# A graph layer over an 8192 x 8192 adjacency matrix: TensorE instead of VectorE turns the blocks of the first five row blocks, and four blocks are kept for later

## The diff under test

- In row blocks 0 to 4 every half block that is to be turned (19 blocks, 38 half blocks, 76 pieces) is a piece of the new kind "P": it is loaded as whole rows by SyncE, summed as an "N" piece is, and turned by TensorE with transposes of 128 x 128, 16 for a piece. Four transposes fill one of three PSUM banks (a group); ScalarE copies the even groups and VectorE the odd ones into the buffer of the turned half block. TensorE's program sets one matmul of an earlier half block between two groups. A slot of the ring is free again when it is summed and turned. Row blocks 5 to 7 keep kind "C" for all they turn.
- `HELD`: for K = 0 to 3 the block (K, K+1) is turned in the first reading too, kept in SBUF, and multiplied once the scale of row block K+1 is known. The second reading has 48 half blocks instead of 56.
- The rows of a piece keep their natural order: VectorE's transpose reads and writes with a stride of 8 elements where it read and wrote runs of 32, and the masks for the degrees are simpler.
- The room of the second held pair is later that of the turned weights, so those are loaded from row block 5 on, where it was row block 2.
- Six "N" pieces lead each row block where it was two. ScalarE's unused output of the sums goes to SBUF, not to PSUM.
- In the second reading the normalisation of a tile moves from VectorE to ScalarE, and the store of the slice weights from GpSimd's queue to SyncE's.

```diff
-HELD = ()
+HELD = (0, 1, 2, 3)
+LEAD = 6
+LAG = 1
+GROUPS = NW
+def by_columns(K):
+    return (0, 0, 0, 0, 0, 6, 7, 8)[K]

 # the order of TensorE's work
+    def flip(self, u):
+        u.flip0 = self.flips
+        self.flips += GROUPS
+        now = self.waiting.pop(0) if self.waiting else None
+        w = 0
+        for i in range(GROUPS):
+            self.items.append(("flip", u, i))
+            if now is not None and i >= 1:
+                self.matmul(now, w)
+                w += 1
+        if now is not None:
+            self.matmul(now, w)

 # plan_readings, for each row block K
-        for item in sums[:2] + spread(below + keep, sums[2:]) + [("C", h, K) for h in range(2)]:
+        for item in sums[:LEAD] + spread(keep + below, sums[LEAD:]) + [("C", h, K) for h in range(2)]:
...
-            u = Unit(K, h, J, J == 0, J == last, (2 * K + h) % 4)
+            u = Unit(K, h, J, J == 0, J == last, (2 * K + h) % 4, "C" if J < by_columns(K) else "P")
...
+            order.free(u.buf_before)
+            if u.kind == "P":
+                order.flip(u)
+            if J < K:
+                order.waiting.append(u)
+                order.waiting += carried
...
+            if u.kind == "C":
+                while len(order.waiting) > 1:
+                    order.contract()

 # SyncE: load of a piece that isn't "C"
-                    sp.wait_ge(piece_v, p.prev + 1)
-                    sp.wait_ge(piece_a, p.prev + 1)
+                    sp.wait_ge(piece_v, p.prev.n + 1)
+                    sp.wait_ge(piece_a, p.prev.n + 1)
+                    if p.prev.kind == "P":
+                        sp.wait_ge(flipped, piece_flipped(p.prev))

 # TensorE
+            def flip(u, i):
+                g = u.flip0 + i
+                p = u.pieces[i // (GROUPS // 2)]
+                if i % (GROUPS // 2) == 0:
+                    pe.wait_ge(a_in[p.slot], p.landed)
+                    if p.J == p.K:
+                        pe.wait_ge(diag_done, 4 * p.K + 2 * p.h + p.r + 1)
+                if g >= 3:
+                    pe.wait_ge((copied_a, copied_v)[(g - 3) % 2], (g - 3) // 2 + 1)
+                elif g == 2:
+                    pe.wait_ge(c_copied, 1)
+                w0 = 2 * (i % (GROUPS // 2))
+                for w in range(2):
+                    for t in range(2):
+                        src = raw[:, p.slot, t * BK:(t + 1) * BK].rearrange("p (c w) -> p w c", w=NW)[:, w0 + w, :]
+                        at = (2 * w + t) * P
+                        ins = pe.transpose(flip_bank(g)[:, at:at + P], src, ident[:, :])
+                ins.then_inc(flipped, 1)

 # ScalarE (VectorE has the same for the odd groups, with tensor_copy and copied_v)
+            def copy_flip():
+                _, u, i = flips.pop(0)
+                act.wait_ge(flipped, u.flip0 + i + 1)
+                to, bank = flip_copy(u, i)
+                act.activation(to, bank, ACT.Copy).then_inc(copied_a, 1)
+            def copy_flips(now):               # called behind each piece's sums
+                for more in (4, 0):
+                    if len(flips) > more and flips[more][1].pieces[flips[more][2] // (GROUPS // 2)].n + LAG <= now:
+                        copy_flip()

 # VectorE: the transpose of a "C" piece
-                dve.transpose(columns(u)[:, :, p.r * PR:(p.r + 1) * PR].rearrange("p w (u q) -> p u w q", q=Q),
-                              raw[:, p.slot, :].rearrange("p (u w q) -> p u w q", u=UP, q=Q)).then_inc(piece_v, 1)
+                dve.transpose(columns(u)[:, :, p.r * PR:(p.r + 1) * PR].rearrange("p w (q u) -> p u w q", u=UP),
+                              raw[:, p.slot, :].rearrange("p (u q w) -> p u w q", u=UP, w=NW)).then_inc(piece_v, 1)

 # GpSimd: rows of a "C" piece
-                    src = bass.AP(at.tensor, at.offset, [[64 * N, 8], [N, 32], [1, WC]])
+                    src = bass.AP(at.tensor, at.offset, [[32 * N, 8], [N, 32], [1, WC]])

 # second reading: GpSimd's store goes to SyncE, VectorE's normalisation to ScalarE
-                    if q < LATE:
-                        pool.dma_start(sw_dram[q * P:(q + 1) * P, :], sw[:, q % 2, :]).then_inc(sw_out[q % 2], 16)
+            def store_sw(q):
+                wait_step(sp, sw_done, "weights", q)
+                sp.dma_start(sw_dram[q * P:(q + 1) * P, :], sw[:, q % 2, :]).then_inc(sw_out[q % 2], 16)
-                    dve.tensor_scalar(xn[:, q % XN, :], src, mean, inv, ALU.subtract, ALU.mult).then_inc(xa_done, 1)
+                    act.activation(xn[:, q % XN, :], x1[:, q, :], ACT.Identity, scale=rstd[:, q:q + 1],
+                                   bias=shift[:, q:q + 1]).then_inc(xa_done, 1)
```

More of the change, by code:

```diff
@@ L83, in piece @@
         slot = self.n % SLOTS
-        count = self.count[kind]
+        count = self.count["C" if kind == "C" else "N"]
         count[slot] = count.get(slot, 0) + (64 if kind == "C" else 16)
         p = Piece(self.n, slot, self.held.get(slot), count[slot], kind, K, h, r, J, unit)
-        self.held[slot] = self.n
+        self.held[slot] = p
         self.n += 1
@@ L91, in unit, with __init__, matmul, contract @@
     def unit(self, u):
-        pieces = [self.piece("C", u.K, u.h, r, u.J, u) for r in range(2)]
-        u.ready = pieces[-1].n + 1
-        return u, pieces
+        u.pieces = [self.piece(u.kind, u.K, u.h, r, u.J, u) for r in range(2)]
+        u.ready = u.pieces[-1].n + 1
+        return u, u.pieces
+class TensorOrder:
+    def __init__(self):
+        self.items, self.waiting, self.m, self.flips = [], [], 0, 0
+    def matmul(self, u, w):
+        self.items.append(("matmul", u, w))
+        if w == NW - 1:
+            u.m, u.end = self.m, len(self.items)
+            self.m += 1
+    def contract(self):
+        u = self.waiting.pop(0)
+        for w in range(NW):
+            self.matmul(u, w)
+    def free(self, u):
+        while u is not None and u.m is None:
+            self.contract()
+    def flip(self, u):
[10 more added lines that the diff above has]
+            self.matmul(now, w)
+    def degrees(self, K):
+        self.items.append(("degrees", K, len(self.items)))
 def plan_readings(blocks, ring):
-    first, second, order = [], [], []
+    first, second, order = [], [], TensorOrder()
     buf_user, seq = {}, 0
-    held = {}
+    carried = []
+    held_before = []
+    def take(u, buf):
+        u.buf = buf
+        u.buf_before = buf_user.get(buf)
+        buf_user[buf] = u
     for K in range(blocks):
-        skip = K + 1 if K in HELD else K
         last = K + 1 if K in HELD else K
-        sums = [("N", h, r, J) for J in range(skip + 1, blocks) for h in range(2) for r in range(2)]
+        sums = [("N", h, r, J) for J in range(last + 1, blocks) for h in range(2) for r in range(2)]
         below = [("C", h, J) for J in range(K) for h in range(2)]
         keep = [("H", h, K + 1) for h in range(2)] if K in HELD else []
-        row, diagonal = [], []
-        for item in sums[:2] + spread(below + keep, sums[2:]) + [("C", h, K) for h in range(2)]:
+        row, diagonal, held = [], [], []
+        for item in sums[:LEAD] + spread(keep + below, sums[LEAD:]) + [("C", h, K) for h in range(2)]:
             if item[0] == "N":
@@ L116, in plan_readings @@
             kind, h, J = item
-            u = Unit(K, h, J, J == 0, J == last, (2 * K + h) % 4)
+            u = Unit(K, h, J, J == 0, J == last, (2 * K + h) % 4, "C" if J < by_columns(K) else "P")
             row.append(ring.unit(u))
             if kind == "H":
-                u.buf = ("held", h)
-                held.setdefault(K, []).append(u)
+                take(u, ("held", K % 2, h))
+                held.append(u)
             else:
-                u.buf = ("turned", seq % TURNED)
+                take(u, ("turned", seq % TURNED))
                 seq += 1
[L125 to L130, removed]
-        first.append(row)
[L132 to L142, removed]
+            order.free(u.buf_before)
[4 more added lines that the diff above has]
+                order.waiting += carried
+                carried = []
+            elif J == K:
+                diagonal.append(u)
+            if u.kind == "C":
+                while len(order.waiting) > 1:
+                    order.contract()
+        first.append(row)
+        order.degrees(K)
+        if K < blocks - 2:
+            order.waiting += held_before + diagonal
+        else:
+            carried = held_before + diagonal
+        held_before = held
     third = {b for b in range(TURNED)} - {u.buf[1] for u in diagonal}
@@ L147, in plan_readings @@
         for J in range(start, blocks):
-            u = Unit(I, h, J, J == start, J == blocks - 1, (f + 2) % 4)
+            u = Unit(I, h, J, J == start, J == blocks - 1, (f + 2) % 4, "C")
+            i = len(second)
             second.append((f, *ring.unit(u)))
[L150 to L153, removed]
+            take(u, ("turned", min(third) if i == 0 else (i + seq) % 2))
             if i == 1:
[L155 to L162, removed]
```

(120 more changed lines are left out.)

300 lines of the change are left out of this document (140 added, 160 removed).

## The computation

```python
def gnn(x, adj, W):                                # x is already normalised
    A_hat = adj + eye(N)
    d = sum(A_hat, axis=1) ** -0.5
    return relu((d[:, None] * A_hat * d[None, :]) @ (x @ W.T))

x = x + gnn(layernorm(x), adj, gnn_W)
# then a layer on slices of layernorm(x):
sw = softmax(((xn @ W_x.T + b_x) @ W_slice.T + b_slice) / temp)    # (N, 8 heads, 64 slices)
st = sum over N of sw * (xn @ W_fx.T + b_fx), divided by sum(sw)   # 64 tokens
out = x + (sw applied to mixer(st)) @ out_w.T + out_b
```

## The kernel as it stood

| | us |
|---|---|
| median of 3 runs | 1655.82 (1652.62 to 1656.65) |
| the profiled execution | 1655.15 (span 1653.0) |
| TensorE busy, mean granted clock | 1219.0 (74%), 0.887 of full speed |
| VectorE busy | 1189.4 (72%) |
| GpSimd busy | 946.2 (57%) |
| ScalarE busy | 679.2 (41%) |
| adj by GpSimd's queue | 1,024 transfers of 256 KB, 726.4 us of GpSimd |
| adj by SyncE's queue | 112 transfers of 1024 KB |
| moved by DMA | 438.68 MB, mean 265 GB/s |

### Its profile

The page is one execution under the profiler, slowest core; times in us unless marked ns, Lnnn a source line. Parts: engine busy times, 40 slices in busy tenths (PEclk is TensorE's granted clock), DMA queues, the critical chain, the costliest instruction groups (busy, mean ns, idle before and its releaser), DMA issues.

```text
span 1653.0 us, 13935 instructions
## 1 busy us (share of the span) xinstructions
PE 1219.0 (74%) x3170; PEld 589.4 (36%) x3170; DVE 1189.4 (72%) x1702; ACT 679.2 (41%) x2897; POOL 946.2 (57%) x1266
## 2 busy tenths in 40 slices
PE   1005243477587598598899789898898989896698
PEld 1002021233233243343344344444444444442454
DVE  4566575766867888798699579786868768675644
ACT  2444444544544555455555013433333333335111
POOL 1022312434536465577487558999999899875001
PEclk9998667778799699799899899999999999998589
DMA  8999999999999999999799768887888788794455
GB/s 281 410 313 327 328 316 317 312 300 339 316 293 321 304 294 312 293 290 292 211 292 292 220 196 240 245 248 238 267 251 247 231 250 251 224 265 118 91 134 146
DMA packets 240435, 438.68 MB, mean 265 GB/s; under 512 B 88264, under 2 KB 138568, under 8 KB 240352
## 3 DMA queue, kind: packets, MB, share of 16 engines
q0 software_dynamic: 153472, 288.45, 59.5%
q1 hardware_dynamic: 86880, 149.35, 27.5%
HBM read 415.69 MB, written 20.97 MB: 264 GB/s over the span
## 4 chain that ended last, share of the span: by engine, by line
PE 38%; DVE 22%; DMA 22%; POOL 10%; issue 5%; ACT 2%; SPq 1%; DVEq 0%; ACTq 0%; POOLq 0%
PE acc L608 25%; DMA raw<-in_adj 22%; DVE turned L953 9%; POOL raw L1383 8%; PE acc L808 4%; DVE part_c L973 3%; PE bank_ab L695 3%; DVE part_n L959 2%; DVE raw L969 1%; DVE store L992 1%; ACT bank_ab L831 1%; PE bank_c L688 1%; PE bank_c L690 1%; PE bank_c L689 1%; DVE turned L1157 1%
## 5 line engine op out<-in xcount | busy, mean ns | idle before, releaser
L1383 POOL DMA_DIRECT2D raw<-in_adj x1024 | 726.4, 716 | 506.9 <-DVE part_n L959 232.3
L608 PE MATMUL acc<-turned,store 128*128 128x512 f32 x2048 | 942.4, 618 | 91.0 <-DVE turned L953 79.8
L953 DVE STREAM_TRANSPOSE turned<-raw 128x2048 f32<-128x2048 f32 x256 | 583.9, 2297 | 135.4 <-PE acc L608 128.9
L608 PEld LDWEIGHTS acc<-turned,store 128*128 128x128 f32 x2048 | 405.6, 200 | 605.7 <-issue 522.8
L831 ACT ACTIVATE bank_ab<-raw 128x256 f32<-128x256 f32 x576 | 213.9, 371 | 266.6 <-DMA raw<-in_adj 183.2
L885 ACT ACTIVATE turned<-turned,neg_mx 128x64 f32<-128x64 f32 x512 | 170.6, 336 | 190.0 <-POOL turned L1429 189.6
L973 DVE TENSOR_REDUCE part_c<-raw 128x3 f32<-128x768 f32 x144 | 135.6, 942 | 92.4 <-DMA raw<-in_adj 91.3
L959 DVE TENSOR_REDUCE part_n<-raw 128x1 f32<-128x1024 f32 x112 | 132.2, 1208 | 76.5 <-DMA raw<-in_adj 76.5
L825 ACT ACTIVATE bank_ab<-raw 128x1024 f32<-128x1024 f32 x112 | 114.8, 1025 | 93.0 <-DMA raw<-in_adj 88.5
L638 PE MATMUL bank_d<-mid,row_st 128*128 128x4 f32 x32 | 8.1, 359 | 178.7 <-DVE nat L1023 178.7
L831 ACT ACTIVATION_READ_ACCUMULATOR bank_ab<-raw 128x1 f32 x576 | 107.5, 187 | 0.0
(11 more groups left out here) (220 smaller groups left out, 926.3 us busy)
## 6 DMA issues: line engine op xcount, KB each, us to landing
raw<-in_adj POOLq DMA_DIRECT2D x1024, 256.0 KB, 6.3
raw<-in_adj SPq DMA_DIRECT2D x112, 1024.0 KB, 9.6
raw<-sw_dram SPq DMA_DIRECT2D x64, 256.0 KB, 6.9
sw_dram<-turned POOLq DMA_DIRECT2D x56, 256.0 KB, 4.6
store<-in_x SPq DMA_DIRECT2D x32, 128.0 KB, 5.8
x_in<-in_x SPq DMA_DIRECT2D x16, 256.0 KB, 4.3
out_x<-turned POOLq DMA_DIRECT2D x16, 256.0 KB, 4.4
x_in<-in_L_ffn_hy_in_w SPq DMA_DIRECT2D x9, 256.0 KB, 4.8
```

Source lines behind the costliest of these rows:

```text
L608: ins = pe.matmul(acc[b][:, :], sup[:, u.J * NW + w, :], columns(u)[:, w, :], start=(u.first and w == 0), stop=(u.last and w == NW - 1), s ...
L953: dve.transpose(columns(u)[:, :, p.r * PR:(p.r + 1) * PR].rearrange("p w (u q) -> p u w q", q=Q), raw[:, p.slot, :].rearrange("p (u w q) - ...
L1383: pool.dma_start(raw[Q * a:Q * (a + 1), p.slot, :], src).then_inc(g_in[p.slot], 16)
```

## On the chip

The kernel now needs 13.4% more time.

The changed kernel takes 1876.36 us (median of 4 runs, 1875.23 to 1880.74) where the kernel before took 1655.82 us: a ratio of 1.134, 95% interval 1.132 to 1.137. It is 221 us slower.

What follows compares the result with a forecast made beforehand. It took adj transfers to bound the first reading, with TensorE limiting the changed first five row blocks and the second reading. 1656 - 35 - 50 = 1571 us; it predicted 1572 us, between 1530 and 1630 us.

Steps and rivals of the forecast that it cites:

- Row blocks five to seven stay as they are: First reading, row blocks 5 to 7: bound by transfers and VectorE, taken as unchanged, with no term in the sum.
- The rival that it named for strides: First five row blocks: strided TensorE transposes take 0.335 us, 678 us in all, kernel about 1750 us; slower overall 0.09.
- The gain of 35 us in the first five row blocks: First reading: whole-row loads speed transfers, but TensorE's work and waits leave about 495 us; gain 35 us.
- The size of TensorE's part: First five row blocks: 1,216 transposes at 0.16 us and 608 passes at 0.445 us, 195 + 271 = 466 us.
- The gain of 50 us in the second reading: Second reading, TensorE the limit: eight of 56 half blocks go, 57 us of passes, counted as 50 us.
- The 57 us of matmul passes that were counted off: Second reading: 8 of 56 half blocks go, 128 passes of 0.445 us, 57 us.

## Looking back

### Why the prediction was wrong

The prediction was 1572 us, 84 us faster; the kernel took 1876.4 us, 221 us slower.

**The main cause of the loss is the new layout of a turned piece, not that TensorE turns blocks.** So that a piece keeps its rows in natural order, two access patterns changed, and both got slower. (1) VectorE's transpose reads and writes elements 8 apart, and takes 3.90 us instead of 2.30 us; 180 of these are left. (2) GpSimd's transfers take 256 successive rows instead of groups of 32 rows, 64 apart, and a MB takes 4.16 us of the 16 DMA engines instead of 3.41. The group of the transpose and the row of GpSimd's queue, first in the kernel before (span 1653.0 us), then in the changed one (1875.4 us):

```profile
L953 DVE STREAM_TRANSPOSE turned<-raw 128x2048 f32<-128x2048 f32 x256 | 583.9, 2297 | 135.4 <-PE acc L608 128.9 <-DMA raw<-in_adj 6.4
q0 software_dynamic: 153472, 288.45, 59.5%
...
L1131 DVE STREAM_TRANSPOSE turned<-raw 128x2048 f32<-128x2048 f32 x180 | 696.2, 3898 | 165.4 <-PE acc L725 165.4
q0 software_dynamic: 59136, 193.00, 42.8%
```

With both undone (the same work, though its sums mix rows), the kernel takes 1693.7 us: 183 of the 221 us come back. With the transpose alone undone it takes 1752.1 us (124 us back), with the order of rows alone 1871.7 us (5 us back, hardly more than the spread). The sum of the parts is less than the whole, and the stages show where. Behind row block 7 the transpose alone is the loss: 819.4 us in the changed kernel, 818.1 with the old order of rows, 729.6 with the old transpose, 731.3 in the kernel before. In row blocks 5 to 7, which take 487.5 us, VectorE and the transfers both limit, and mending one leaves the other: 480.9 us with the old order of rows, 452.7 with the old transpose, 392.0 with both.

**"Row blocks five to seven stay as they are" was the step that failed first.** They went from 355.8 to 487.5 us. The prediction spoke of these stages as bound by transfers and VectorE, and then put the two edits that touch just these at nothing, without a reason: its sum has no term for a transpose longer than 2.30 us or for a lower rate of GpSimd's transfers. The rival that it named for strides was about TensorE's weights: transposes at their full 0.335 us each, and a kernel of about 1750 us. There the stride cost no time. In the kernel before, TensorE turns the mixer's weights from contiguous data (first two rows), and in the changed kernel blocks at a stride of 8 elements (last two); in both the next pass starts 0.44 us after the four transposes did:

```profile
395.73 0.60 PE L616 MATMUL bank_c<-ident,x_in 128*128 128x128 f32 x4
396.17 1.02 PE L608 MATMUL acc<-turned,store 128*128 128x512 f32 x2
...
337.39 0.60 PE L703 MATMUL bank_c<-ident,raw 128*128 128x128 f32 x4
337.84 1.02 PE L725 MATMUL acc<-turned,store 128*128 128x512 f32 x2
```

A single weight load did get longer, 188 ns in the median against 143 ns for the contiguous transposes of tiles in the same kernel, but it lay under the work before it. The kernel was slower than before, as that rival said, but not by its mechanism.

The Trainium skill has a rule for such strides (Advanced Engine Details and Errata, section "SBUF Cachelines": lines of 16 bytes, and accesses that each fall on a different line pay a penalty); a stride of 8 float32 is 32 bytes. For VectorE the runs agree in direction, 3.90 against 2.30 us, and add that reading alone (3.86 us) or writing alone (3.88 us) is enough.

**The gain of 35 us in the first five row blocks: 0.** The prediction set 495 us, of which 466 are TensorE's work, against 531 us of transfers. Row block 4 has its sums and its scale at 568.5 us, and had them at 565.9 in the kernel before, so both sides of that difference were too low. The size of TensorE's part was on the safe side: it was busy 424.7 us up to there. Four transposes and the two passes of a matmul follow each other every 1.30 us, 0.44 us of it for the four, so 0.11 us each where 0.16 was taken. In the timeline of TensorE in the changed kernel (start, length, what):

```profile
336.10 0.60 PE L703 MATMUL bank_ab<-ident,raw 128*128 128x128 f32 x4
336.53 1.02 PE L725 MATMUL acc<-turned,store 128*128 128x512 f32 x2
337.39 0.60 PE L703 MATMUL bank_c<-ident,raw 128*128 128x128 f32 x4
```

What failed was to add the five row blocks up as one stage and take the larger of the two sums. Every row block loads the same 33.5 MB, but the half blocks to turn grow from 4 to 10. Row blocks 0 to 2 were 26.9 us quicker (done at 308.8 instead of 335.7 us), with full transfers at about 375 GB/s and TensorE busy 95 of the 180 us from 20 to 200. Row blocks 3 and 4 were 29.5 us slower (259.7 instead of 230.2 us): between 300 and 500 us TensorE was busy 182 of 200 us and the transfers fell to 0.69 to 0.80. Idle time of TensorE in the early row blocks could not be used for the later ones.

**The gain of 50 us in the second reading: a loss of 88 us, and no gain even without the two slow patterns.** The prediction looked at TensorE, GpSimd and ScalarE there, and had no term for VectorE; 96 transposes at 1.60 us more are 154 us of it. Between 1200 and 1300 us VectorE's transposes are 43.3% of the chain that ends last and the passes of TensorE (acc) 17.8%, where the passes were 70.7% in the kernel before. Neither engine is full (from 1060 to 1700 us VectorE is busy 488 and TensorE 496 of 640 us): each works in order, and they wait for each other in turn. TensorE waits for a small subtraction (L1312) that stands behind two long transposes on VectorE, and VectorE then waits for a buffer that TensorE's passes (L725) still read. From the timelines of the two engines (start, length, what, and in brackets the wait before it):

```profile
1242.87 7.61 DVE L1131 STREAM_TRANSPOSE turned<-raw 128x2048 f32<-128x2048 f32 x2
...
1252.89 0.44 PE L801 MATMUL bank_ab<-ident,store 128*128 128x128 f32 x1 [8.68 <-DVE xnT L1312]
...
1256.54 7.87 PE L725 MATMUL acc<-turned,store 128*128 128x512 f32 x16
...
1264.53 7.75 DVE L1131 STREAM_TRANSPOSE turned<-raw 128x2048 f32<-128x2048 f32 x2 [7.36 <-PE acc L725]
```

The first kind of wait is 121.6 us from 1060 to 1700 us, the second 121.1 us. With the transpose in runs again, the time behind row block 7 fell from 819.4 to 729.6 us.

With both patterns undone the rest behind row block 7 took 729.5 us, against 731.3 us before. The 57 us of matmul passes that were counted off (eight half blocks) had gone from it, but TensorE was then busy 91 of 100 us instead of 95, with 230 instructions in 100 us instead of 243, and three things show beside it: between 1100 and 1480 us it waited 43.9 us for VectorE ahead of a tile's transpose (27.3 before), VectorE waited 119.7 us for buffers (69.4 before), and the 16 passes that follow a gap take up to 8.3 us where they take 6.87 otherwise. Behind one gap of 3.86 us the granted clock was 0.50 (1.2 GHz) from 1232 to 1238 us, and the 16 passes took 7.94 us; the means over stretches of 80 to 100 us between 1100 and 1480 us were 0.91 to 0.94, where they were 0.95 to 0.98 in the kernel before. The likely reason is that the same 60 tiles are spread over 48 half blocks instead of 56, so that more of them stand in pairs behind one half block, in two engines that each work in order with only two buffers between them. This is read from the trace and was not isolated by a run.

**What stays open.** Even without the two patterns the forecast of 1572 us is 122 us too low: about 39 us of that lie in the first five row blocks, 36 in row blocks 5 to 7 and 48 behind them. With both patterns undone the kernel is still 37 us slower than before (1693.7 against 1656.4 us), nearly all of it in row blocks 5 to 7 (392.0 against 355.8 us). The turning of the mixer's weights moved into row blocks 5 to 7, as their room holds kept blocks until then, and the transfers are less full than before in that stretch (0.93 against 0.99). What that, and the other edits there, cost was not tried alone. Why the one order of rows moves bytes faster than the other is open too. It is the faster one that has more packets (105,216 against 59,136), but the further ones hold 16 bytes each; the 4 KB packets are as many in both, and one takes 269 ns on average with successive rows and 208 ns in the old order.

### What to carry to other kernels

An edit that only reorders elements is priced like one that adds work: look up every instruction and every transfer whose access pattern it touches, above all in the stages that the change is not about, and measure one of each. Take a stage that gets heavier step by step apart into its steps, and take the larger of the two engines in each, not of the totals. And undo suspects together as well as alone: two limits of the same stage hide each other, and the one that gave back 5 us alone was worth 58 us once the other was gone.

### What the runs showed of the hardware

- A float32 transpose of 128 x 2048 elements on VectorE takes 2.30 us with runs of 32 elements on both sides, 3.86 us if only the reads are 8 elements apart, 3.88 us if only the writes are, and 3.90 us with both: the penalties do not add. The two one-sided figures are means of 180 transposes in one execution each.
- Four float32 transposes of 128 x 128 between matmul passes cost TensorE 0.44 us, 0.11 us each, with the data contiguous and at a stride of 8 elements alike. A weight load took 188 ns in the median at the stride and 143 ns from contiguous data, but lay under other work.
- GpSimd's transfers of 256 KB to 32 partitions, of rows of 1 KB: rows in groups of 32, 64 apart, 3.36 to 3.45 us for a MB of the 16 engines and 717 ns of GpSimd to issue; 256 successive rows, 4.09 to 4.21 us for a MB and 589 ns to issue. The form that is cheaper to issue, with fewer packets, is the slower one: a 4 KB packet takes 264 to 272 ns on average, against 208 to 214 ns.
- Pieces loaded as whole rows of 4 KB by SyncE moved 373 to 378 GB/s over 180 us while TensorE, VectorE and ScalarE worked and GpSimd was idle.
